# Graph network in three gather and sum stages: layer 1's order of work, per-slot scans and copies, and a semaphore for the last wide store

### What does this kernel compute?

```python
def edge_layer(feat, efeat, W_e, b_e, bias, src, dst):
    ew = (efeat @ W_e + b_e).reshape(E, in_f, out_f)
    msg = jnp.einsum('ei,eio->eo', feat[src], ew)
    summed = jax.ops.segment_sum(msg, dst, num_segments=N)
    cnt = jax.ops.segment_sum(jnp.ones((E,), feat.dtype), dst, num_segments=N)
    return summed / jnp.maximum(cnt, 1.0)[:, None] + bias

def rgcn_layer(x, src, dst, edge_type, W, root, bias):
    out = x @ root + bias
    x_src = x[src]
    for r in range(W.shape[0]):                       # 8 relations
        mask = (edge_type == r).astype(x.dtype)
        s = jax.ops.segment_sum(x_src * mask[:, None], dst, num_segments=x.shape[0])
        cnt = jax.ops.segment_sum(mask, dst, num_segments=x.shape[0])
        out = out + (s / jnp.clip(cnt, 1.0)[:, None]) @ W[r]
    return out

x = layernorm(x + edge_layer(x, edge_attr, W_e, b_e, bias, src, dst))
h = relu(rgcn_layer(x, src, dst, edge_type, W1, root1, b1))    # 16 -> 32
x = layernorm(x + rgcn_layer(h, src, dst, edge_type, W2, root2, b2))  # 32 -> 16
```

### Which lines change?

In layer 1, VectorE takes all the work on the next chunk's rows (sums, squares, scaling, outer product) ahead of the group sums of this chunk. ScalarE does the copies of that chunk's turns next, then this chunk's root part, its row copies, and the mask of the next chunk. The scans count their semaphore once per slot in all layers, and the row copies are made one slot at a time in layer 1 and in the last chunk of each layer; in layer 1 the next chunk's scan of a slot waits only for that slot's copy. The wide store of the last chunk of layers 0 and 1 counts a semaphore of its own, `wide_last`; GpSimd waits for the narrow stores and the other wide ones before it adds the carry of layers 0 and 1, and VectorE (before layer 1's first group sums and after layer 1) and GpSimd (before layer 2's carry) wait for `wide_last`.

```diff
--- before.py
+++ after.py
@@ -375,6 +375,7 @@
         group_scan_ready = sem("group_scan_ready")
         group_back_done = sem("group_back_done")
         idx1_ready = sem("idx1_ready")
+        wide_last = sem("wide_last")
         gquery_made = sem("gquery_made")
         gabove_ready = sem("gabove_ready")
         gabove_used = sem("gabove_used")
@@ -450,6 +451,8 @@
 
 
         GOT = 16 * K
+        STORED_LAST = 32 * HALF - 16
+        ROWS_OUT = (1, GRP, 1)
 
         @block.sync
         def _(sp):
@@ -528,10 +531,14 @@
             def store(layer, n, k):
                 j, f = k % 2, SLOTS[n]
                 of = rows[j][:, 0:K * f].rearrange("p (k f) -> p k f", k=K)
-                sp.wait_ge(layer["rows"], k + 1)
+                sp.wait_ge(layer["rows"], ROWS_OUT[n] * (k + 1))
                 if layer is not L2:
                     sp.dma_start(d_sum_t[n][:, chunk(k), :], of).then_inc(layer["stored"][j], 16)
-                sp.dma_start(d_grp_t[:, chunk(k), AT[n]:AT[n] + f], of).then_inc(layer["stored"][j], 16)
+                wide = sp.dma_start(d_grp_t[:, chunk(k), AT[n]:AT[n] + f], of)
+                if layer is not L2 and k == CHUNKS - 1:
+                    wide.then_inc(wide_last, 16)
+                else:
+                    wide.then_inc(layer["stored"][j], 16)
 
             load0(0)
             load0(1)
@@ -560,7 +567,7 @@
                 store(L2, 2, k)
 
 
-            sp.wait_ge(L2["scan"], CHUNKS)
+            sp.wait_ge(L2["scan"], GRP * CHUNKS)
             sp.wait_ge(gidx_ready, 1)
 
             def load_nodes(k, s, u):
@@ -649,7 +656,7 @@
             for k in range(CHUNKS):
                 gather0(k)
             pool.wait_ge(L0["stored"][0], 32 * HALF)
-            pool.wait_ge(L0["stored"][1], 32 * HALF)
+            pool.wait_ge(L0["stored"][1], STORED_LAST)
             pool.wait_ge(no_group_stored, 32)
             add_carry(0, d_a0[:, :], group_carry[:, 0:SLOTS[0]])
             pool.wait_ge(carry_added, 16)
@@ -659,7 +666,7 @@
             for k in range(CHUNKS):
                 gather1(k)
             pool.wait_ge(L1["stored"][0], 32 * HALF)
-            pool.wait_ge(L1["stored"][1], 32 * HALF)
+            pool.wait_ge(L1["stored"][1], STORED_LAST)
             add_carry(1, d_a1[:, :], group_carry[:, AT[1]:AT[1] + SLOTS[1]])
             pool.wait_ge(L1["sum"], CHUNKS)
             pool.iota(gq_i[:, :], [[GRP, QTILES]], base=-1, channel_multiplier=NCOL).then_inc(pool_made, 1)
@@ -673,6 +680,7 @@
             pool.wait_ge(gidx_ready, 1)
             pool.wait_ge(L2["stored"][0], 16 * HALF)
             pool.wait_ge(L2["stored"][1], 16 * HALF)
+            pool.wait_ge(wide_last, 32)
             add_carry(2, d_grp[:, :], group_carry[:, :])
             pool.wait_ge(carry_added, 48)
 
@@ -979,7 +987,7 @@
             def groups_go_on(layer, n, j, i):
 
                 if i:
-                    act.wait_ge(layer["scan"], i * 2 + j - 1)
+                    act.wait_ge(layer["scan"], GRP * (i * 2 + j - 1))
                 act.wait_ge(groups_marked, 1)
                 f = SLOTS[n]
                 act.activation(keep[j][:, 0:f, 1:], over_rows(same_grp[:, chunk(i * 2 + j)], f, K),
@@ -987,13 +995,18 @@
 
             def sums_out(layer, n, k):
 
-                act.wait_ge(layer["scan"], k + 1)
                 if k >= 2:
                     act.wait_ge(layer["stored"][k % 2], (16 if layer is L2 else 32) * (k // 2))
-                size = SLOTS[n]
-                act.activation(rows[k % 2][:, 0:K * size].rearrange("p (c q) -> p c q", c=K),
-                               scanned[:, 0:size * (K + 1)].rearrange("p (q c) -> p c q", c=K + 1)[:, 1:, :],
-                               ACT.Copy).then_inc(layer["rows"], 1)
+                parts = GRP if layer is L1 or k == CHUNKS - 1 else 1
+                size = SLOTS[n] // parts
+                for part in range(parts):
+                    act.wait_ge(layer["scan"], GRP * k + GRP // parts * (part + 1))
+                    cols = slice(part * size, (part + 1) * size)
+                    ins = act.activation(rows[k % 2][:, 0:K * SLOTS[n]].rearrange("p (c q) -> p c q", c=K)[:, :, cols],
+                                         scanned[:, 0:SLOTS[n] * (K + 1)]
+                                         .rearrange("p (q c) -> p c q", c=K + 1)[:, 1:, cols], ACT.Copy)
+                    if layer is L1 or part == parts - 1:
+                        ins.then_inc(layer["rows"], 1)
 
             def copy_turns(layer, k, to, used):
                 act.wait_ge(layer["turned"], k + 1)
@@ -1044,6 +1057,9 @@
                 act.wait_ge(L1["stat"], 3 * k + 3)
                 act.activation(stat[:, 2, :], stat[:, 1, :], ACT.Sqrt, bias=eps[:, :], scale=1.0 / FEAT) \
                     .then_inc(L1["std"], 1)
+
+            def x1_turned(j, i):
+                k = i * 2 + j
                 for g in range(GROUPS):
                     above(act, L1["msg"], 4 * k + g - 1)
                     act.wait_ge(L1["turned"], 4 * k + g + 1)
@@ -1053,25 +1069,26 @@
 
             def layer1(j, i, ahead):
                 k = i * 2 + j
-                groups_go_on(L1, 1, j, i)
-                if k:
-                    sums_out(L1, 1, k - 1)
                 if ahead:
                     x1_ahead(1 - j, i + j)
+                    x1_deviation(1 - j, i + j)
+                    x1_turned(1 - j, i + j)
                 act.wait_ge(L1["msg"], 4 * k + 4)
                 act.wait_ge(L1["grouped"], 2 * k + 1)
                 act.activation(u_src[:, chunk(k), :], ps_msg[j][:, 0:K * 2 * HID]
                                .rearrange("p (k f) -> p k f", k=K)[:, :, HID:], ACT.Copy).then_inc(L1["root_saved"], 1)
+                sums_out(L1, 1, k)
                 if ahead:
-                    x1_deviation(1 - j, i + j)
-
+                    groups_go_on(L1, 1, 1 - j, i + j)
+
+            groups_go_on(L1, 1, 0, 0)
             x1_ahead(0, 0)
             x1_deviation(0, 0)
+            x1_turned(0, 0)
             for k in range(CHUNKS):
                 layer1(k % 2, k // 2, k < CHUNKS - 1)
 
 
-            sums_out(L1, 1, CHUNKS - 1)
             act.wait_ge(bias_in, 16 * (3 + GRP))
 
 
@@ -1400,7 +1417,7 @@
             def group_sums(layer, n, k, source, f, parts):
 
 
-                dve.wait_ge(layer["scan"], k)
+                dve.wait_ge(layer["scan"], GRP * k)
                 if layer is L1:
                     dve.tensor_tensor(slots(n)[:, :, 0:f, 1:], source.unsqueeze(1).to_broadcast([P, GRP, f, K]),
                                       hot[:, :, chunk(k)].unsqueeze(2).to_broadcast([P, GRP, f, K]), ALU.mult) \
@@ -1416,16 +1433,20 @@
                     dve.memset(slots(n)[:, :, :, 0:1], 0.0).then_inc(layer["grouped"], 1)
                 else:
                     dve.tensor_copy(slots(n)[:, :, :, 0], slot_sums(n)[:, :, :, K]).then_inc(layer["grouped"], 1)
-                dve.wait_ge(layer["rows"], k)
                 dve.wait_ge(layer["mask"], k + 1)
                 dve.wait_ge(layer["grouped"], parts * (k + 1))
                 size = GROUP_F[n] if GROUP_F[n] < HID else HID // 2
-                for a in range(0, SLOTS[n], size):
-                    cols = slice(a * (K + 1), (a + size) * (K + 1))
-                    ins = dve.tensor_tensor_scan(scanned[:, cols],
-                                                 keep[k % 2][:, a:a + size, :].rearrange("p f c -> p (f c)"),
-                                                 group_part[:, cols], 0.0, ALU.mult, ALU.add)
-                ins.then_inc(layer["scan"], 1)
+                for slot in range(GRP):
+                    if layer is L1 and k:
+                        dve.wait_ge(layer["rows"], GRP * (k - 1) + slot + 1)
+                    elif slot == 0:
+                        dve.wait_ge(layer["rows"], k)
+                    for a in range(slot * GROUP_F[n], (slot + 1) * GROUP_F[n], size):
+                        cols = slice(a * (K + 1), (a + size) * (K + 1))
+                        ins = dve.tensor_tensor_scan(scanned[:, cols],
+                                                     keep[k % 2][:, a:a + size, :].rearrange("p f c -> p (f c)"),
+                                                     group_part[:, cols], 0.0, ALU.mult, ALU.add)
+                    ins.then_inc(layer["scan"], 1)
 
             def messages(layer, j, i, a, b, scale_of, between=None):
 
@@ -1515,7 +1536,7 @@
             def sum_carry(n, layer, meanwhile=None):
 
                 size = SLOTS[n]
-                dve.wait_ge(layer["scan"], CHUNKS)
+                dve.wait_ge(layer["scan"], GRP * CHUNKS)
                 dve.tensor_copy(group_tail[:, 0:size].rearrange("p (j f) -> p j f", j=GRP), slot_sums(n)[:, :, :, K]) \
                    .then_inc(group_row_ready, 1)
                 if meanwhile is not None:
@@ -1595,20 +1616,19 @@
                 k, nxt = i * 2 + j, (1 - j, i + j)
                 if ahead:
                     x1_sums(*nxt)
```

(12 more changed lines are left out.)

### What did one profiled run look like?

How to read it: one execution, slowest core, us unless ns; L and a number is a source line. 1 busy time by engine, 2 the same in 40 slices (tenths; PEclk the granted TensorE clock), 3 DMA queues, 4 the chain that set the end, 5 groups by cost and what they waited for, 6 DMA issues and landing times.

```text
span 2043.1 us, 17731 instructions
## 1 busy us (share of the span) xinstructions
PE 1166.3 (57%) x4882; PEld 731.5 (36%) x4882; DVE 1309.6 (64%) x2408; ACT 877.9 (43%) x1821; POOL 1411.7 (69%) x1394
## 2 busy tenths in 40 slices
PE   3667877887614545544544155455555541777776
PEld 1323433333204434544544122222222211555555
DVE  5988899888735666666667155455455553566675
ACT  3646867665503344434434244344444411222232
POOL 4777776777647777777775377777777755766670
PEclk9979999998855555555555576677667765788778
DMA  6325555454312443344344212222222224444441
GB/s 203 85 64 123 127 124 137 113 125 104 74 24 43 115 115 98 95 114 110 85 114 113 78 31 40 34 37 40 40 36 35 39 37 107 127 125 124 121 133 48
DMA packets 227233, 180.67 MB, mean 88 GB/s; under 512 B 129772, under 2 KB 204882, under 8 KB 227034
## 3 DMA queue, kind: packets, MB, share of 16 engines
q1 hardware_dynamic: 176786, 139.46, 24.2%
q0 software_dynamic: 47664, 39.99, 12.0%
q10 hardware_dynamic: 2696, 0.23, 0.1%
HBM read 81.00 MB, written 102.37 MB: 90 GB/s over the span
## 4 chain that ended last, share of the span: by engine, by line
POOL 58%; issue 20%; PE 9%; DVE 8%; DMA 3%; ACT 2%; DVEq 0%; SPq 0%; ACTq 0%; POOLq 0%
POOL x_src L604 19%; POOL scratch L604 19%; POOL got L604 17%; PE ps_m L903 3%; POOL arena L686 1%; DVE scanned L1425 1%; PE ps_hist L912 1%; PE ps_hist L914 1%; ACT rows L994 1%; DMA group_sums<-rows 1%; DVE arena L1686 1%; DVE x_src L1702 1%; DVE x_src L1710 1%; DVE arena L1706 1%; PE ps_m L831 1%
## 5 line engine op out<-in xcount | busy, mean ns | idle before, releaser
L604 POOL DMA_INDIRECT x_src<-in_x,src_i x392 | 399.0, 1018 | 153.0 <-issue 132.9
L604 POOL DMA_INDIRECT got<-group_sums,last_of_src x392 | 400.0, 1020 | 126.1 <-issue 124.2
L604 POOL DMA_INDIRECT scratch<-group_sums,last_of_src x392 | 393.7, 1004 | 124.6 <-issue 123.9
L766 PE MATMUL ps_m<-w,turned 128*128 128x512 f32 (+1 forms) x616 | 373.6, 719 | 90.2 <-DVE prod_both L1439 67.6
L966 ACT ACTIVATE sign_out<-ps_hist,arena 128x392 f16<-128x392 f32 x392 | 227.3, 584 | 120.0 <-PE ps_hist L718 115.9
L1425 DVE TENSOR_TENSOR_SCAN scanned<-keep,group_part 128x240 f32<-128x240 bf16 (+1 forms) x448 | 259.2, 646 | 19.4 <-ACT rows L994 11.4
L686 POOL DMA_INDIRECT arena<-group_sums,gidx x200 | 211.3, 1056 | 86.0 <-issue 56.5
L821 PE MATMUL ps_turn<-ident,prod_both 128*128 128x128 f32 x224 | 60.9, 428 | 298.2 <-DVE prod_both L1590 298.2
L994 ACT ACTIVATE rows<-scanned 128x952 f32<-128x952 f32 (+2 forms) x84 | 190.7, 2270 | 38.6 <-DVE scanned L1425 38.6
L756 PE MATMUL ps_turn<-ident,padded 128*128 128x128 f32 x224 | 49.0, 359 | 247.7 <-DVE padded L1658 247.0
L1439 DVE TENSOR_TENSOR prod_both<-ps_m,rel 128x512 f32<-128x512 f32 x112 | 70.0, 625 | 187.7 <-PE ps_m L766 186.6
(11 more groups left out here) (222 smaller groups left out, 2191.4 us busy)
## 6 DMA issues: line engine op xcount, KB each, us to landing
group_sums<-rows SPq DMA_DIRECT2D x56, 896.0 KB, 6.0
group_sums<-rows SPq DMA_DIRECT2D x56, 476.0 KB
arena<-edge_src SPq DMA_DIRECT2D x28, 896.0 KB, 6.6
group_sums<-rows SPq DMA_DIRECT2D x28, 448.0 KB, 5.0
x_src<-in_x,src_i POOLq DMA_INDIRECT x392
got<-group_sums,last_of_src POOLq DMA_INDIRECT x392
scratch<-group_sums,last_of_src POOLq DMA_INDIRECT x392
x_src<-in_x SPq DMA_DIRECT2D x20, 280.0 KB
```

The lines of the kernel that those rows point to most:

```text
L604: pool.indirect_dma_start(out=to[:, t, :], out_offset=None, in_=table, in_offset=bass.IndirectOffsetOnAxis(ap=of[:, k * K + t:k * K + t + ...
L766: mm = pe.matmul(ps_msg[g % 2][:, cols * t:cols * (t + at_once)], turns[:, g * P:(g + 1) * P], w[:, t:t + at_once, :], start=True, stop=True)
```

### How long did it take before?

| what | us |
|---|---|
| median of 3 runs | 2035.69 |
| lowest and highest run | 2031.16, 2040.45 |
| the profiled execution, its own time | 2044.9 |
| its span | 2043.1 |
| VectorE busy | 1309.6 (64%) |
| GpSimd busy | 1411.7 (69%) |
| TensorE busy | 1166.3 (57%) |
| ScalarE busy | 877.9 (43%) |

### What was expected?

The prediction took GpSimd's issue of the gathers as the bound. Terms of 10.5 (layer 1), 3.0 (layer 0) and 1.2 us (layer 2) made 14.7, less about 1 for the carry beside the wide store: 2022 us, range 2014 to 2030.

### Faster or slower?

The kernel now needs 0.66% less time.

The kernel after took 2021.72 us, median of 15 runs (2010.07 to 2041.39), the kernel before 2035.69 us in 15 runs of the same session (2026.74 to 2047.83). The ratio is 0.9934, 95% interval 0.9916 to 0.9952: 13.4 us less, with 9.8 to 17.1 us in the interval. The longest run after, 2041.39 us, was in a slower state and is not in the ratio. The profiled execution took 2022.16 us (span 2020.4).

A forecast was written before the change was run, and what follows sets the result against it.

The forecast's parts named there:

- What bounds the layer: Layer 1: GpSimd's issue of the gathers sets the pace, 124 of its 126 us idle being plain issue, none waiting for VectorE.
- only the tail counts: Layer 1: for 27 of 28 chunks the reordering lies off the path; only what follows the last gather matters.
- layer 1, last chunk's rows worked on first: Layer 1's tail: outer product at about 1115, last scans starting at about 1128.8, 5.5 us earlier.
- layer 1, row copy per slot: Layer 1's tail: only a last quarter of the 3.25 us row copy stays behind the scans, 2.4 us less.
- layer 1, carry ahead of the wide store, net of the slower carry: Layer 1's tail: the carry no longer waits for the last wide store, about 2.6 us less.
- a share of 1: Part of about 1 us taken off the total because the carry's transfer runs beside the wide store.
- layer 0, row copy per slot: Layer 0's end: its 1.83 us row copy in four pieces gives 1.3 us.
- layer 0, carry ahead of the wide store, net: Layer 0's end: not waiting for its wide store gives about 1.7 us.
- layer 2, row copy per slot: Layer 2's end: it gets only the row copy in pieces, 1.2 us.
- The scans of the last chunk wait for ScalarE's mask copy: Layer 1's tail: scans wait for ScalarE's earlier row copies (four of about 0.85 us) and 1.69 us mask copy.
- nothing is added per chunk: Per chunk: no added cost but three short copies on ScalarE, which has room.
- The way to the other side: Layer 1: VectorE's loop 1 us longer than the gathers' period over 28 chunks, about 2050 us; slower had chance 0.03.

### Why was the prediction right, and which step of it was not?

**The main cause.** The kernel became 13.4 us faster, and 11.7 us of it are seen at the three ends of layers, in which GpSimd has no gather to issue: 3.4 in layer 0, 7.3 in layer 1, 1.0 in layer 2, by the two profiles. The forecast was 13.7 us, 2022 us against 2021.72. What makes the gain is the copying per slot and the early carry: with both of them and layer 1 in its old order the kernel took 2022.74 us, ratio 0.9928, not told apart from the whole change at 0.9934 (both intervals are some 4 to 5 us wide to either side). Each alone gave about 10 us, 0.9951 for the wide store's semaphore and 0.9952 for the slots, though the tails in their profiles account for 6.6 and 4.4 us of it. The new order of layer 1 gave nothing alone: 0.9997.

**What bounds the layer: right.** It was said that GpSimd's issue of the gathers sets layer 1's pace and that only the tail counts. After the change, none of GpSimd's gaps within layer 1's gathers is a wait for VectorE: all 391 gaps between them are issue, 128.8 us. That only the tail counts held less well, as the failed step below shows.

**The terms of the tail.** What was forecast, and what the profile after shows against the one before:

| term, us less | forecast | measured |
|---|---|---|
| layer 1, last chunk's rows worked on first | 5.5 | 5.88 |
| layer 1, row copy per slot | 2.4 | 2.28 |
| layer 1, carry ahead of the wide store, net of the slower carry | 2.6 less a share of 1 | 3.35 (4.01 - 0.66) |
| layer 0, row copy per slot | 1.3 | 1.22 |
| layer 0, carry ahead of the wide store, net | 1.7 less a share of 1 | 1.60 (3.16 - 1.56) |
| layer 2, row copy per slot | 1.2 | 1.14 |
| layer 1, landing of the last gather | not seen | 4.20 more |

The scans of the last chunk wait for ScalarE's mask copy, as the forecast had it: the mask ended at 1115.07 and they began at 1115.09. One reading in the forecast is slightly off: the 7.43 us of the stores run from the second store's start at 1142.47, not from the end of the row copy at 1142.09.

How the net of the early carry comes about can be seen in layer 0, first in the profile before (the carry and the next gather), then in the one after (the last row copies ahead of them):

```profile
581.57 1.63 POOL L627 DMA_INDIRECT group_sums<-group_carry,carry_row  x1 [27.40 <-DMA group_sums<-rows]
585.12 0.99 POOL L604 DMA_INDIRECT got<-group_sums,last_of_src  x1 [1.93 <-DMA group_sums<-group_carry,carry_row]
```

```profile
555.52 2.29 ACT L1005 ACTIVATE rows<-scanned 128x238 f32<-128x238 f32 x4 [17.09 <-DVE scanned L1446]
...
561.40 3.23 POOL L634 DMA_INDIRECT group_sums<-group_carry,carry_row  x1 [22.43 <-DMA group_sums<-rows]
566.51 0.99 POOL L611 DMA_INDIRECT got<-group_sums,last_of_src  x1 [1.89 <-DMA group_sums<-group_carry,carry_row]
```

From the end of the row copy to the carry it is 3.59 us instead of 6.75. Beside the wide store, though, the carry needs 5.11 us to the next gather instead of 3.55. Half of the head start of 3.16 us is paid back here. With only the wide store's semaphore changed the same stretch took 3.78 us, so layer 0's payback differs from kernel to kernel.

**The step that failed.** The forecast took the new order as costless outside the tail ("nothing is added per chunk"), and it took the arrival of the last rows as given. Neither held. With the chunk's rows first, ScalarE copies the sums of two chunks before just at the end of a chunk's gathers, and SyncE's two stores, 1.8 MB, fall there: the first 0.09 us before the last gather of the layer in the profile after, where the kernel before had it 4.8 us after the first work on that gather's rows. This costs twice.

- The last gather's rows came 6.68 us after its start instead of 2.48. Holding the stores of that one chunk brought back 2.37 us and took 4.48 us from the tail.
- GpSimd's pauses ahead of the 114th, 226th and 338th gather fall at a chunk's second gather, so at the same place. They are 1.9 to 2.0 us in all four kernels with the old order, and 1.50 to 6.71 us in the three with the new order and its stores in place. In the profile after one of three was long, which is the 4.6 us more of idle time (3.5 us less of busy time hid most of it: the gathers took 1.1 us more); in the run with only that one chunk's stores held, two were long, and layer 1 lost 5.0 us in its gathers where it gained 4.5 in the tail (0.9923 against 0.9934).

Holding every store of layer 1 until about 6.5 us behind a chunk's last gather took both away, with pauses of 1.91 to 1.96 us and a landing of 2.37 us: 2011.48 us, ratio 0.9875. Against the same kernel in the old order (2022.74 us) that is 11 us, 6.0 in the tail and 5.7 in the gathers, whose busy time fell from 402.4 to 396.6 us. So the order's gain in the tail was put down rightly, and the forecast did not see that, together with the copies per slot, it also makes the gathers shorter; as the change was made, the place of the stores took most of both back.

That the sum still fell on the forecast is in part luck. The terms of the tail that were forecast measured 15.5 us against 13.7, 1.65 of the difference from the early carry; the late landing took 4.2 back, the longer gathers 1.1, and of the measured 13.4 us some 2.8 stand in neither the tails nor layer 1's gathers. That is inside the interval of 9.8 to 17.1.

The Trainium skill, page "DMA: Bandwidth & Descriptors", section "Queues, rings and completion order", has each DMA engine turn in rounds between the queues it has work for, a packet at a time. That fits a small transfer being slowed and not blocked beside stores of another queue. The trace bears out the slowing only: the gather started at 1090.84 was worked on at 1097.52, 6.4 us after the second store's issue, about when that pair's transfers were through. That the gather's packets waited in turn with those of the stores was not looked at.

**The way to the other side: not taken.** It was feared that VectorE's loop, now waiting in order for gather, Square and Sqrt, comes out longer than the gathers' period. Its wait for the reduced squares is there (24.1 us over 28 chunks), but it still waited 175.6 us in layer 1 for gathered rows (188.2 before): 22.1 ahead of the first chunk and 5.7 a chunk behind it. The loop has that much to spare.

**What stays open.** What GpSimd does in its pauses isn't shown: no packet of an instruction queue lies inside the three of layer 1 in the profile after. The even 112 gathers between them point to the loading of its program, and the Trainium skill, page "Runtime: NRT & Kernel Launch", section "Instruction fetch mechanics", tells of an instruction memory refilled by DMA in blocks of equal size, at a cost that it calls mostly hidden; if the pauses are that, they weren't hidden here, at 2 us each. Layer 0's gathers took 531.0 us in the one profile of the kernel before and 517.4 to 524.5 in the seven others. Of the 13.5 us between the profiles before and after, 7.6 are shorter pauses of GpSimd there (14.65 us in three before, 7.07 after) and 5.9 shorter busy time; such pauses ran from 1.15 to 6.19 us in layer 0 over all eight profiles. That two of those seven ran the old layer 0 and took 522.1 and 523.7 says that most of the difference is no effect of the change, not that all of it is.

### What carries over to other kernels?

Where one engine issues transfers back to back, look for the gain in the ends of the stages, where it has nothing to issue: cut the last chunk's chain into pieces, and let the next stage wait only for the bytes it reads. An order that is off the critical path still decides when its stores run; before moving it, see what else is in flight at the new time, and if the stores meet gathers that somebody waits for, hold them a few microseconds with a wait. Here that wait of a few lines made the new order worth 11 us, where alone and without it the order gave nothing.

### What did the runs show of the hardware that was not expected?

- GpSimd's stream of indirect DMAs, 0.95 us each with 0.30 between, stops for about 2 us every 112 of them. In layer 1 the stop took 3.9 to 6.7 us in the five cases in which the first of two 896 KB stores had been issued 1.9 to 2.3 us ahead of it, and 1.5 to 2.0 us in the four in which that store came 1.1 us ahead or later.
- A gather of 128 rows whose first use came 2.4 us after its start took 6.7 us beside the same stores, and 4.4 us in the kernel with only the new order.
- A carry of 128 rows with add, issued while a wide store is under way, took 3.8 to 5.1 us to the next gather in layer 0 and 4.0 to 4.2 us in layer 1, against 3.4 to 3.7 us behind finished stores.
- The gathers that run during VectorE's scans take longer, 1.34 us instead of 0.95. In the kernel before:

```profile
1098.69 1.34 POOL L604 DMA_INDIRECT got<-group_sums,last_of_src  x1 [0.30 <-issue]
1100.33 1.35 POOL L604 DMA_INDIRECT got<-group_sums,last_of_src  x1 [0.30 <-issue]
1101.98 0.95 POOL L604 DMA_INDIRECT got<-group_sums,last_of_src  x1 [0.30 <-issue]
```

with scans from 1096.97 to 1101.47. No run tested that.
